# Gated message pass: one gather in 75 issued row by row from SyncE instead of by GpSimd

**Trace summary.** The page is one execution under the profiler, slowest core; times in us unless marked ns, Lnnn a source line. Parts: engine busy times, 40 slices in busy tenths (PEclk is TensorE's granted clock), DMA queues, the critical chain, the costliest instruction groups (busy, mean ns, idle before and its releaser), DMA issues.

```text
span 6792.8 us, 137160 instructions
## 1 busy us (share of the span) xinstructions
PE 6268.4 (92%) x36789; PEld 5440.4 (80%) x36790; DVE 3673.3 (54%) x14393; ACT 2510.6 (37%) x4891; POOL 4830.0 (71%) x4908
## 2 busy tenths in 40 slices
PE   4899999999899999799999999999999999999998
PEld 3788888888677777588888888888888888888887
DVE  7788888886223323355555555555555555555554
ACT  4677777776111111123332332333233233323223
POOL 3577777773677777477777777777777777777776
PEclk7899999999999999855555555555555555555555
DMA  6566666666888888533333333333333333333332
GB/s 202 192 226 219 218 222 227 223 218 209 297 305 304 293 294 308 187 94 94 94 94 95 94 95 94 94 94 94 95 94 94 94 94 94 94 95 94 94 94 78
DMA packets 503197, 1068.87 MB, mean 157 GB/s; under 512 B 271118, under 2 KB 363379, under 8 KB 464451
## 3 DMA queue, kind: packets, MB, share of 16 engines
q1 hardware_dynamic: 222526, 597.39, 24.0%
q0 software_dynamic: 207184, 436.93, 23.5%
q10 hardware_dynamic: 73074, 29.50, 1.6%
HBM read 764.45 MB, written 302.13 MB: 157 GB/s over the span
## 4 chain that ended last, share of the span: by engine, by line
POOL 43%; issue 14%; POOLq 0%; DMA 0%; PE 0%; DVE 0%; DVEq 0%; ACT 0%; SPq 0%; ACTq 0%
POOL g_got L2094 43%; POOLq L2090 0%; POOLq L183 0%; DMA g_idx<-idx_dram 0%; PE g_seg L2197 0%; DMA g_got<-rows_p,g_idx 0%; DMA g_x_row<-x_mid 0%; DMA out<-g_row 0%; DVEq L2103 0%; ACT L2221 0%; POOLq L2066 0%; DVE g_sums L2106 0%; SPq L193 0%; DVE g_row L2280 0%; PE g_node L2169 0%
## 5 line engine op out<-in xcount | busy, mean ns | idle before, releaser
L2094 POOL DMA_INDIRECT g_got<-rows_p,g_idx x3125 | 2957.6, 946 | 1021.0 <-issue 1021.0
L2187 PE MATMUL g_edge<-w_edge,g_attr 32*128 32x192 f32 (+2 forms) x7500 | 2360.1, 500 | 31.1 <-DMA g_attr<-in_edge_t 31.1
L2187 PEld LDWEIGHTS g_edge<-w_edge,g_attr 32*128 32x128 f32 x7500 | 2044.9, 327 | 98.5 <-issue 74.9
L2197 PEld LDWEIGHTS g_seg<-g_hot,g_msg 128*97 128x97 f32 x6250 | 1067.2, 280 | 570.4 <-DVE g_sums L2106 343.3
L2287 DVE TENSOR_TENSOR g_got<-g_got,g_edge 128x960 f32<-128x960 f32 x625 | 721.5, 1154 | 1434.3 <-DMA g_got<-rows_p,g_idx 1427.8
L2197 PE MATMUL g_seg<-g_hot,g_msg 128*97 128x32 f32 x6250 | 1143.0, 350 | 263.8 <-DVE g_sums L2106 253.8
L2232 ACT ACTIVATE g_got<-g_got 128x480 f32<-128x480 f32 x625 | 376.5, 602 | 2723.2 <-DVE g_got L2287 2723.2
L1093 POOL DMA_INDIRECT a_z_got<-g_rows,a_z_src x816 | 943.0, 1156 | 268.2 <-issue 230.8
L1049 ACT ACTIVATE blk<-a_build 128x784 bf16<-128x784 f32 x1184 | 966.1, 823 | 420.4 <-PE a_build L1044 418.7
L1444 PE MATMUL a_y<-g,blk 128*128 128x288 bf16 x7252 | 1065.1, 285 | 0.2 <-ACT blk L1049 0.2
L1093 POOL DMA_INDIRECT b_z_got<-g_rows,b_z_src x816 | 772.8, 947 | 402.5 <-issue 214.9
(11 more groups left out here) (297 smaller groups left out, 4351.2 us busy)
## 6 DMA issues: line engine op xcount, KB each, us to landing
blocks_a<-blk SPq DMA_DIRECT2D x148, 1568.0 KB
blk<-blocks_a SPq DMA_DIRECT2D x148, 1568.0 KB
g_got<-rows_p,g_idx POOLq DMA_INDIRECT x3125
g_attr<-in_edge_t SPq DMA_DIRECT2D x625, 80.0 KB, 2.1
g_rows<-g SPq DMA_DIRECT2D x48, 288.0 KB
a_z_got<-g_rows,a_z_src POOLq DMA_INDIRECT x816
b_z_got<-g_rows,b_z_src POOLq DMA_INDIRECT x816, 5.0
rows_p<-b_pre_row ACTq DMA_DIRECT2D x73, 96.0 KB
```

Source lines behind the costliest of these rows:

```text
L2094: pool.indirect_dma_start(got[:, k, t * pitch:t * pitch + width], None, table, bass.IndirectOffsetOnAxis(idx[:, at:at + 1], axis=0))\
L2187: i = pe.matmul(p_edge[:, RING3[k], a:b], edge[:, k, t * P:(t + 1) * P], w_edge[:, a - first:b - first], start=True, stop=True)
L2197: i = pe.matmul(p_seg[:, 0:WIN], msg[:, k, t, :], hot[:, k, t, :], start=t == 0, stop=t == TPC - 1)
```

**Starting point.**

- median of 3 runs: 6811.24 us (6798.77 to 6814.64)
- profiled execution: 6794.83 us, span 6792.8 us
- GpSimd gathers of the gated pass (L2094): x3125, 2957.6 us busy
- TensorE edge products (L2187): x7500, 2360.1 us busy
- TensorE window sums (L2197): x6250, 1143.0 us busy
- share of the chain of waits that ended last: GpSimd 43%, issue 14%

**Reference program.**

```python
def _L1_gnn_ref(x, edge_index, edge_attr, mW1, mb1, mW2, mb2, gW1, gb1, gW2, gb2, ...):
    src, dst = (edge_index[0], edge_index[1])
    edge_input = jnp.concatenate([x[src], edge_attr], axis=-1)
    messages = _gelu(edge_input @ mW1 + mb1) @ mW2 + mb2
    gates = jax.nn.sigmoid(_gelu(edge_input @ gW1 + gb1) @ gW2 + gb2)
    aggregated = jax.ops.segment_sum(messages * gates, dst, num_segments=x.shape[0])
    ...
```

**Patch.** In windows of three bodies (15 chunks), 40 times, the fifth tile of one chunk is no longer gathered by GpSimd. SyncE loads that tile's 128 row numbers into one partition, reads each into a register, and issues one transfer of one row (768 bytes) into a buffer `far`, ten rows after each chunk's attribute load. At the window's end it copies the buffer into the chunk's slot. In the first chunk of every body GpSimd now issues the fifth tile first (or waits for SyncE's copy) and waits for it before the last of its other gathers.

```diff
@@ -86,11 +86,16 @@
 RING2, BACK2 = [0, 1, 0, 1, 0], [1, 3, 2, 2, 2]
 RING3, BACK3 = [0, 1, 2, 0, 1], [2, 2, 5, 3, 3]
 CREDIT = 5
+
+
+FAR_EVERY, FAR_FIRST, FAR_ROWS = 3, 5, 10
+FARS = (BODIES - FAR_FIRST) // FAR_EVERY
+FAR_CHUNKS = [(FAR_FIRST + FAR_EVERY * q + FAR_EVERY - 1) * UNROLL for q in range(FARS)]
 def free_at(count, back):
     return count + (CREDIT + 1 - back)
 def done_at(count):
     return count + (CREDIT + 1)
-def skewed(eng, bodies, before, stages, blocks=(), blocks_before=None):
+def skewed(eng, bodies, before, stages, blocks=(), blocks_before=None, group=1, beside=None):
     most = max(skew for _, skew in [*stages, *blocks])
     peeled = max(1, -(-most // UNROLL))
     def place(first, k, skew):
@@ -108,9 +113,16 @@
                 stage(body * UNROLL + kk, kk, total * UNROLL + kk, total)
     for item in range(peeled * UNROLL):
         emit(item // UNROLL, item % UNROLL, lambda skew: item >= skew)
-    with eng.Fori(peeled, bodies) as b:
-        for k in range(UNROLL):
-            emit(b, k, lambda skew: True)
+    if beside:
+        assert (bodies - peeled) % group == 0
+        with eng.Fori(0, (bodies - peeled) // group) as q:
+            for n in range(group * UNROLL):
+                emit(q * group + (peeled + n // UNROLL), n % UNROLL, lambda skew: True)
+                beside(q, n)
+    else:
+        with eng.Fori(peeled, bodies) as b:
+            for k in range(UNROLL):
+                emit(b, k, lambda skew: True)
     for item in range(most):
         emit(bodies + item // UNROLL, item % UNROLL, lambda skew: item < skew)
 def gnn(nc, x, src, dst_tiles, dst_rows, edge_t, W0T, b0, W1T, b1, W2, b2, mW1, mb1, mW2T, mb2,
@@ -200,8 +212,9 @@
         def columns_at(eng, reg, j):
             eng.reg_load(reg, block_at[0:1, bass.ds(j, 1)])
             return eng.snap(reg, min_val=0, max_val=SCRATCH)
-        def gathered_at(body):
-            return body * (16 * TPC) + 16 * TPC
+        def gathered_at(body, k):
+            tiles = TPC if k else TPC - 1
+            return body * (16 * tiles) + 16 * tiles
         def prepare(g3):
             with ExitStack() as own:
                 names, slots = semaphores(own)
@@ -2077,6 +2090,7 @@
                 hot = tmp("hot", [P, 5, TPC, WIN])
                 msg = tmp("msg", [P, 5, TPC, D1])
                 edge = tmp("attr", [ED, 5, CE])
+                far, far_row = tmp("far", [P, 2 * D]), own.enter_context(nc.sbuf_tensor(name + "far_row", [1, P], I32))
                 zz = tmp("zz", [P, 5, TPC])
                 gate = tmp("gate", [P, 5, TPC])
                 hidden, h_block = tmp("hidden", [D, NB]), tmp("h_block", [D1, NB])
@@ -2089,12 +2103,29 @@
                             k = c % UNROLL
                             pool.wait_ge(free, r * NCHUNK + (c + 1))
                             hold(pool)
-                            for t in range(TPC):
+                            def tile(t, landed):
                                 at = c * TPC + t
                                 pool.indirect_dma_start(
                                     got[:, k, t * pitch:t * pitch + width], None, table,
-                                    bass.IndirectOffsetOnAxis(idx[:, at:at + 1], axis=0))\
-                                    .then_inc(gathered[k], 16)
+                                    bass.IndirectOffsetOnAxis(idx[:, at:at + 1], axis=0)).then_inc(landed, 16)
+
+                            if k:
+                                for t in range(TPC):
+                                    tile(t, gathered[k])
+                                continue
+
+
+                            fars = len([f for f in FAR_CHUNKS if f <= c])
+                            if c not in FAR_CHUNKS:
+                                tile(TPC - 1, last_tile)
+                            for t in range(TPC - 2):
+                                tile(t, gathered[0])
+                            if c in FAR_CHUNKS:
+                                pool.wait_ge(far_done, r * (FARS * 16) + (16 * fars + 16))
+                            else:
+                                pool.wait_ge(last_tile, r * ((BODIES - FARS) * 16) + 16 * (c // UNROLL + 1 - fars))
+                            hold(pool)
+                            tile(TPC - 2, gathered[0])
                 def one_hot(dve, chunk, k):
                     rel = dst_rel[:, bass.ds(chunk * TPC, TPC)].unsqueeze(2).broadcast_to([P, TPC, WIN])
                     cols = window[:, :].unsqueeze(1).broadcast_to([P, TPC, WIN])
@@ -2114,6 +2145,8 @@
                 gathered = slots(name + "gathered")
                 index_in, = names(name + "index_in")
                 edge_ready = slots(name + "edge_ready")
+                far_list, far_done, last_tile = names(name + "far_list", name + "far_done", name + "last_tile")
+                far_in = [names(f"{name}far_in{k}")[0] for k in range(8)]
                 (edge_done, pre_done, msg_done, gelu_done, z_done, tanh_done, gate_done, eq_done,
                  hot_done, seg_done, added, zeroed, moved, x_ready, up_done, h_copied, hidden_done,
                  y_done, stat_done, var_done, std_done, rstd_done, cent_done,
@@ -2145,10 +2178,40 @@
                     def is_stored(j, done):
                         sp.wait_ge(out_stored, done * 16 + 16)
                         sp.sem_inc(out_free, 1)
+                    sp.sem_inc(far_done, 16)
+                    regs = [sp.alloc_register(f"{name}far{k}") for k in range(FAR_ROWS)]
                     with sp.Fori(0, rounds) as r:
+                        def far_rows(q, n):
+                            seen = r * FARS + q
+                            last_n = FAR_EVERY * UNROLL - 1
+                            if n == 0:
+                                sp.dma_start(far_row[:, :], src[bass.ds(q * (FAR_EVERY * UNROLL * TPC)
+                                                                       + (FAR_CHUNKS[0] * TPC + TPC - 1), 1), :, :]
+                                             .rearrange("t p o -> t (p o)")).then_inc(far_list, 16)
+                                return
+                            if n == 1:
+                                sp.wait_ge(far_list, seen * 16 + 16)
+                                hold(sp)
+                                sp.wait_ge(far_done, seen * 16 + 16)
+                                hold(sp)
+                            if n < last_n:
+                                for p in range(FAR_ROWS * (n - 1), min(P, FAR_ROWS * n)):
+                                    reg = regs[p % FAR_ROWS]
+                                    sp.reg_load(reg, far_row[0:1, p:p + 1])
+                                    at = sp.snap(reg, min_val=0, max_val=N - 1)
+                                    sp.dma_start(far[p:p + 1, :], table[bass.ds(at, 1), :]).then_inc(far_in[p // 16], 16)
+                                return
+                            for k in range(8):
+                                sp.wait_ge(far_in[k], seen * 256 + 256)
+                                hold(sp)
+                            sp.wait_ge(z_done, r * NCHUNK + q * (FAR_EVERY * UNROLL) + (FAR_CHUNKS[0] + 1))
+                            hold(sp)
+                            sp.dma_start(got[:, 0, (TPC - 1) * 2 * D:TPC * 2 * D], far[:, :]).then_inc(far_done, 16)
+
                         skewed(sp, BODIES, r * BODIES,
                                [(attributes, 0)],
-                               [(load, 19), (store, 24), (is_stored, 25)], r * (BODIES - 1))
+                               [(load, 19), (store, 24), (is_stored, 25)], r * (BODIES - 1),
+                               group=FAR_EVERY, beside=far_rows)
                     left_blocks(sp, [load, store, is_stored])
                 @block.gpsimd
                 def _(pool):
@@ -2282,7 +2345,7 @@
                             .then_inc(out_done, 1)
                     with dve.Fori(0, rounds) as r:
                         def pre(chunk, k, count, body):
-                            dve.wait_ge(gathered[k], gathered_at(body))
+                            dve.wait_ge(gathered[k], gathered_at(body, k))
                             dve.wait_ge(edge_done, done_at(count))
                             dve.tensor_tensor(got[:, k, :], got[:, k, :],
                                               p_edge[:, RING3[k], 0:TPC * 2 * D], ALU.add)\
```

**Forecast.** The prediction took SyncE to bound the pass: 102 us of rows, 15 of its own transfers and 4 of landings made 121 us a window against 93.8, 1,090 us more over 40, so 7,900 us, lowered to 7,800 (range 7,450 to 8,050).

**After the run.** The kernel now needs 29.4% more time.

| | before | after |
|---|---|---|
| median | 6812.17 us (6798.77 to 6814.64, 4 runs) | 8809.39 us (8807.18 to 8811.02, 4 runs) |
| span of the profiled execution | 6792.8 us | 8805.4 us |
| GpSimd gathers of the pass | 2957.6 us busy | 2930.3 us busy |
| idle time of GpSimd ahead of them | 1021.0 us | 3055.0 us |

The ratio is 1.2937, with a 95% interval of 1.2914 to 1.2959: the change costs 1,997 us.

The account below looks back on a forecast made before the run.

Parts of the forecast that it names:

- GpSimd sets the pace of the pass at 1.25 us a gather, and 40 gathers fewer are worth 50 us: Gated pass: 946 ns a gather plus 0.30 us of issue; taking 40 of 3,125 saves 50 us if nobody else slows.
- GpSimd's new wait for its own last tile is free: GpSimd in the pass: a gather lands about 1.8 us after its issue, and three other gathers (3.8 us) stand between.
- SyncE has 78 us to spare in a window, and the rest of its work takes 15 us and the landings 4: SyncE, per 15 chunks (93.8 us): 78 us free, 15 us own transfers, 2 us each for the list's and rows' landing.
- A row costs SyncE 0.80 us, read from eight such pairs in an earlier stage: Register load and one-row transfer on SyncE: two earlier pairs take 1.6 us, so 128 rows need 102 us a window.
- The attribute loads, held up in SyncE's order, starve TensorE: Attribute loads behind the rows, five chunks ahead of TensorE: pipeline falls to SyncE's pace, 1,090 us more.

**Why the direction was right and the time too low.**

The kernel went from 6812.17 to 8809.39 us. The main cause: SyncE is taken up for 143.9 us by each window of 15 chunks, where GpSimd needed 93.8 us, and 128 alternations of a register load and a one-row transfer, 0.97 us each, make 124 of the 143.9. Forty windows give 2,004 us. The forecast of 7,800 us had the right bottleneck and too low a price for a row.

- *GpSimd sets the pace of the pass at 1.25 us a gather, and 40 gathers fewer are worth 50 us.* Right in kind, and perhaps slightly high. With the register loads alone left out the kernel took 6752.97 us against 6792.68, so 40 us less, in single runs. With one far tile in six bodies, 20 gathers fewer gave 24.2 us, where 25 follow from 1.25 us.
- *GpSimd's new wait for its own last tile is free.* Right: with one far tile in six bodies, where SyncE keeps up, the idle time ahead of GpSimd's gathers is 243.2 us for 798 of them, 0.30 us each, as before.
- *SyncE has 78 us to spare in a window, and the rest of its work takes 15 us and the landings 4.* The sum was right (143.9 less 124 leaves 20 us), its make-up only in part. The wait for the list was 6.9 us in 14 windows, 0.5 us each, and no row's landing was waited for; in their place stood the pause of 2.45 us where SyncE's loop turns back, which the prediction did not have. That the two nearly cancel is luck.
- *A row costs SyncE 0.80 us, read from eight such pairs in an earlier stage.* This is the step that failed; it measured 0.97 us. The sum with it was 121 us a window, and 7,900 us, which was shaded down to 7,800; with 0.97 it is 143 us, and 8,790 us. A small part was in the reading: two rounded starts gave 0.80, where the eight transfers of that stage, from 2801.6 to 2807.4, say 5.8 / 7 = 0.83. The transfer itself was overrated (258 ns against 333) and the load underrated (496 ns in the median against 270). With transfers of the earlier stage's shape (128 rows of 8 bytes) in the same place, the load was 269 ns in the median, the row 0.82 us and the kernel 8063.65 us: nearly what the prediction's sum gives with 0.83 us a row, 8,070. With the ten loads put ahead of the ten transfers, nine loads in ten fell to 0.27 us, and the kernel took 7655.57 us.
- *The attribute loads, held up in SyncE's order, starve TensorE.* This step failed too: the whole pass did fall to SyncE's pace, but by another path. TensorE's edge products waited 32.8 us for attributes in the whole run, as against 31.1 before. It was GpSimd that waited, 48 us in each window, for the copy of the far tile at the window's end. The sum came to no harm, as either path sets the pace to SyncE's window. From the page of the changed kernel:

```profile
L2250 PE MATMUL g_edge<-w_edge,g_attr 32*128 32x192 f32 (+2 forms) x7500 | 2360.1, 500 | 32.8 <-DMA g_attr<-in_edge_t 32.8
```

The trace of the kernel before held the warning. The eight loads of the earlier stage had a minimum, median and maximum of 267, 270 and 446 ns, and the long one was the first, at 2800.9, the only one of the eight whose last transfer ahead was of a single row (the list's own, 5 us earlier). In the view of one line, with the first load alone:

```profile
L1656 SPq TENSOR_LOAD <-b_part_e x1: 446/446/446, 2800.9 to 2800.9; - x1
```

The prediction worked with the usual 270 ns and left this one out, and it took a one-row transfer for equal because its own issue cost the same (335 ns).

That a register load behind one-row transfers is long, and that one behind other loads or behind 128-row transfers is not, is shown. Why is not. Nor is the last transfer alone decisive: behind a 32-row attribute transfer the load took 0.46 us in the kernel with one-row transfers, and 0.28 us in the one with 128-row transfers. In this second kernel, too, it took 0.46 us where a one-row transfer or 100-row transfers had gone just ahead of the attribute transfer. And in the kernel before, a load right behind a 100-row store took 467 ns (at 6785.3 us). So one row is not the only shape that lengthens the next load. The Trainium skill, "DMA: Bandwidth & Descriptors", section "Why a DMA increments its semaphore by 16 and not by 1", says that a transfer runs on the largest number of DMA engines up to 16 that divides the outermost dimension of both its sides, so 10 for 100 partitions, and that for SyncE's transfers the issuing sequencer itself writes what is then missing of the semaphore's increment. By that rule, with a row taken as one undivided piece, the loads were long behind transfers on one and on ten engines and short behind those on 16 (32 and 128 rows), so the trace agrees as far as it goes. That the extra work is what the load waits for is not shown: no run here tests it, and the attempt to split a row in 16 pieces left the transfer unchanged.

**What to carry to other kernels.**

Before work is moved to an idle engine, put its whole instruction time for one period of the loop against the period; here 144 us went into a window of 94, and with the same rows spread over a window twice as long the same code was 24 us faster than the kernel before. Take the price of a sequence from one with the same shape of transfer, look at the maximum beside the median, and ask which instance it is. Where registers are loaded for a row of transfers, load a group of them first: a load and a transfer in turn cost 0.97 us a row, and in groups of ten loads and ten transfers 0.73 us (7.3 us for ten, with the long first load).

**What the runs showed of the hardware.**

- A register load from SBUF on SyncE takes 269 ns in the median behind another load or behind 128-row transfers, and 496 ns (428 to 714) behind one-row transfers. Behind 100-row transfers with a 32-row one after them it took 0.46 us. The Trainium skill, "DMA: Bandwidth & Descriptors", section "Latency and other measured facts", gives about 600 ns as the floor of such a load. The trace does not agree: even the long ones have a median of 496 ns.
- SyncE's load and the transfers around it do not overlap: the 0.97 us of a row are the sum of its instructions and of 0.03 to 0.04 us between any two.
- SyncE stood for 2.45 us where the loop of 15 chunks turned back; why is not shown.
- The issue of a one-row transfer costs 228 ns behind another one and 258 ns behind a load, against 333 ns for 128 rows of 8 bytes. These are rows of 768 bytes; the one-row list of the earlier stage took 335 ns, that of the changed pass 239 ns.
- 5,120 transfers of 768 bytes, issued beside GpSimd's gathers, did not slow these: the kernel with them and without the loads took 6752.97 us, and the one with neither, but one 128-row transfer a window, 6749.48 us (single runs).
